# A graph-attention kernel: the last slot of every chunk fetched row by row by SyncE and ScalarE

**Profile.** One profiled execution on the slowest core, in us unless ns is written; L12 is line 12 of the kernel. 1 busy time (PEld: TensorE's weight loads), 2 busy tenths in 40 slices (PEclk: granted clock), 3 DMA queues, 4 the chain that ended last, 5 costly groups with the idle time before them and its releaser, 6 DMA issues.

```text
span 4084.3 us, 65801 instructions
## 1 busy us (share of the span) xinstructions
PE 3084.3 (76%) x13984; PEld 1830.7 (45%) x13984; DVE 3032.9 (74%) x4216; ACT 1311.8 (32%) x927; POOL 3050.7 (75%) x3222
## 2 busy tenths in 40 slices
PE   4205888888888888889888878888888888888800
PEld 4203545444545454545444544454444444554400
DVE  7357787877787878777878787878777877787753
ACT  3203333333333333333333333333333333333320
POOL 6777777777777777777777777777777777777757
PEclk7556787878788878787887887878778878878755
DMA  7604444444444444445444444444444444444434
GB/s 207 214 20 134 152 145 154 143 148 148 157 140 154 142 156 140 152 143 161 141 154 138 160 140 153 142 158 144 153 144 153 144 152 142 155 144 152 144 117 147
DMA packets 242811, 600.97 MB, mean 147 GB/s; under 512 B 127392, under 2 KB 152187, under 8 KB 225178
## 3 DMA queue, kind: packets, MB, share of 16 engines
q1 hardware_dynamic: 126470, 378.18, 25.9%
q0 software_dynamic: 104288, 216.72, 20.5%
q10 hardware_dynamic: 11700, 3.09, 0.5%
HBM read 360.01 MB, written 237.68 MB: 146 GB/s over the span
## 4 chain that ended last, share of the span: by engine, by line
POOL 52%; issue 22%; DVE 14%; DMA 4%; ACTq 3%; ACT 2%; PE 2%; SPq 1%; POOLq 0%; DVEq 0%
POOL rows L550 49%; DVE sums L1035 5%; DVE banks L1135 5%; ACTq L778 3%; POOL seeds L553 2%; DMA rows<-table,src_c 2%; DMA src_c<-in_src 1%; POOL dump L550 1%; PE banks L646 1%; ACT fade_w L795 1%; ACT dump L803 1%; DMA dump<-running,last_idx 1%; DVE arena L943 1%; PE banks L639 1%; DVE arena L951 0%
## 5 line engine op out<-in xcount | busy, mean ns | idle before, releaser
L550 POOL DMA_INDIRECT rows<-table,src_c x2912 | 2757.1, 947 | 892.9 <-issue 878.8
L706 PE MATMUL banks<-arena 128*128 128x512 bf16 (+1 forms) x10164 | 2260.0, 388 | 3.6 <-DVE arena L1064 3.2
L706 PEld LDWEIGHTS banks<-arena 128*128 128x128 bf16 x10164 | 1045.1, 104 | 1191.8 <-issue 331.8
L687 PE MATMUL banks<-wscore,feat_c 128*128 128x8 f32 x3250 | 675.2, 349 | 741.7 <-DVE banks L1135 720.4
L803 ACT ACTIVATE dump<-sums 128x3300 f32<-128x3300 f32 (+1 forms) x126 | 776.0, 6159 | 1417.1 <-DVE sums L1035 1417.1
L687 PEld LDWEIGHTS banks<-wscore,feat_c 128*128 128x128 f32 x3250 | 663.6, 315 | 797.3 <-DVE banks L1135 552.8
L1035 DVE TENSOR_TENSOR_SCAN sums<-fade_w,banks 128x1716 f32<-128x1716 f32 (+1 forms) x252 | 932.7, 3701 | 8.7
L1135 DVE TENSOR_TENSOR banks<-rows,banks 128x1650 f32<-128x1650 f32 (+2 forms) x252 | 761.9, 3024 | 0.0
L795 ACT ACTIVATE fade_w<-fade 128x3432 f32<-128x3432 f32 (+1 forms) x126 | 383.9, 3046 | 151.9 <-DVE fade L1125 151.9
L1096 DVE TENSOR_TENSOR att<-att,own 128x4 f32<-128x4 f32 x92 | 15.8, 172 | 457.5 <-DMA rows<-table,src_c 429.1
L787 ACT ACTIVATE expd<-expo 128x100 f32<-128x100 f32 (+1 forms) x126 | 36.0, 286 | 821.2 <-issue 512.5
(11 more groups left out here) (172 smaller groups left out, 1102.5 us busy)
## 6 DMA issues: line engine op xcount, KB each, us to landing
running<-dump SPq DMA_DIRECT2D x124, 1700.0 KB
feat_c<-in_feats SPq DMA_DIRECT2D x125, 832.0 KB
own<-table SPq DMA_DIRECT2D x6016, 0.5 KB
own<-table ACTq DMA_DIRECT2D x5760, 0.5 KB
rows<-table,src_c POOLq DMA_INDIRECT x2912, 2.5
rows<-in_x SPq DMA_DIRECT2D x21, 448.0 KB, 4.0
table<-arena SPq DMA_DIRECT2D x14, 462.0 KB, 5.2
out<-fade_w SPq DMA_DIRECT2D x14, 448.0 KB, 4.7
```

Source lines behind the costliest of these rows:

```text
L550: return pool.indirect_dma_start(to, None, rows_of, bass.IndirectOffsetOnAxis(ap=idx, axis=0))
L687: last = pe.matmul(banks[:, 7, SCORES + i * 2 * H:SCORES + (i + 1) * 2 * H], feat_c[:, b, i, :], wscore[:, :, :].rearrange("p a h -> p (a ...
L706: last = pe.matmul(spans_at[:, lo:hi], one_hot[:, 1 - b, g, :], parted[:, g, a, lo:hi], start=(g == 0 and a == 0), stop=(g == SPANS - 1 an ...
```

**Starting point.**

- median of 3 runs: 4084.4 us (4084.22 to 4085.09)
- the profiled execution's own time, and its span: 4086.06 us, 4084.3 us
- busy PE, DVE, ACT, POOL: 76%, 74%, 32%, 75% of the span
- gathers of table rows by GpSimd: 2912
- single-row fetches issued by SyncE, by ScalarE: 6016, 5760
- chain that ended last, by engine: POOL 52%, issue 22%, DVE 14%, DMA 4%, ACTq 3%

**Reference program.**

```python
h = (relu(layernorm(x)) @ W_node.T).reshape(N, 4, 32)     # per node
e = (edge_attr @ W_edge.T).reshape(E, 4, 32)              # per edge
att = sum(concat([h[src], h[tgt], e]) * a, axis=-1)       # per edge, 4 heads
att = where(att > 0, att, 0.2 * att)
m = maximum(segment_max(att, tgt), 0)
ex = exp(att - m[tgt])
denom = segment_sum(ex, tgt) + (E - deg) * exp(-m)
out = x + segment_sum(ex / denom[tgt] * h[src], tgt)
```

**Change tried.** Every chunk but the first and the last one has its slot 24 fetched row by row, and slot 23 lifted; before, one chunk of four had slot 24 lifted and none fetched. GpSimd thus gathers 23 slots in each chunk of the loop, where it had gathered 24, 23, 23, 23. SyncE fetches rows 0 to 63 of the next chunk's slot in two parts of 32 (one on each side of its store), and ScalarE rows 64 to 127 of the slot two chunks ahead in parts of 16 and 20 (before it empties the sums) and 28 (after). The buffer `own` has four places for three, one list of 128 addresses stands for each chunk, and `mask4`, used once at the end, moves into the arena for room.

```diff
-OWN_A_ROUND = 3
-HALF = 64
-A_STEP = OWN_A_ROUND * HALF // ROUND_OF
+PERIOD = 4
+BY_SP = 64
+BY_ACT = P - BY_SP
+SP_PARTS = ((0, 32), (32, 64))
+ACT_PARTS = ((0, 16), (16, 36), (36, 64))
...
-        own = sb("own", [P, OWN_A_ROUND, W])
+        own = sb("own", [P, ROUND_OF, W])
...
-        def own_of(t, r):
-            if isinstance(t, int) and (t == 2 or t >= T - 1):
-                return None
-            return r - 1 if r else None
+        def has_own(t, r):
+            return not (isinstance(t, int) and (t < 1 or t >= T - 1))
...
+        def by_pool(t, r):
+            return [*range(LIFT), *([] if has_lift(t) else [LIFT]), *([] if has_own(t, r) else [CHUNK - 1])]
...
-            def fetch_half(t, i, r, turn):                      # SyncE
-                if isinstance(t, int) and not ROUND_OF <= t < T - 1:
+            def fetch_part(t, part, r, turn):
+                of = (r + 1) % PERIOD
+                if (isinstance(t, int) and not 2 <= t < T - 2) or not has_own(t + 1, of):
                     return
...
-                at = r * A_STEP + i * (A_STEP // 2)
-                starts = pick(at, A_STEP // 2)
...
-                for start, (j, run) in zip(starts, places(at, A_STEP // 2)):
-                    fetch(start, j, run)
+                starts = pick(j * BY_SP + part[0], part[1] - part[0])
...
+                for run, start in enumerate(starts):
+                    fetch(start, j, part[0] + run)
 
             def load_fetch_store(t, b, before, r, turn):
                 load_chunk(t, b, before, r, turn)
-                fetch_half(t, 0, r, turn)
+                fetch_part(t, SP_PARTS[0], r, turn)
                 if not (isinstance(t, int) and t < 2):
                     store_running(t - 2)
-                fetch_half(t, 1, r, turn)
+                fetch_part(t, SP_PARTS[1], r, turn)
...
-                for c in range(CUT if last else lift_slot(r) if has_lift(t) else CHUNK if own_of(t, r) is None else CHUNK - 1):
+                for c in range(CUT) if last else by_pool(t, r):
                     gather(rows[:, b, c, :], table, src_c[:, b, c:c + 1]).then_inc(rows_in[b], 16)
...
             def weigh_fetch_empty(t, b, before, r, turn):       # ScalarE
                 exps(t, b)
                 widen(t, b)
-                fetch_half(t, 0, r, turn)
+                for part in ACT_PARTS[:-1]:
+                    fetch_part(t, part, r, turn)
                 empty(t, b, before, r, turn)
-                fetch_half(t, 1, r, turn)
+                fetch_part(t, ACT_PARTS[-1], r, turn)
```

More of the change, by code:

```diff
@@ L67, in gnn_kernel @@
     ROUNDS = T // ROUND_OF
-    OWN = ROUNDS * OWN_A_ROUND
     ROW_BYTES = 4 * W
@@ L71, in gnn_kernel @@
     LISTS = ROUNDS * ROUND_OF
-    assert T % ROUND_OF == 1 and 2 * HALF == P and LISTS <= P
+    assert T % ROUND_OF == 1 and LISTS <= P
     assert E == QP * QT * PIECE and RUN == T * CHUNK and T % 2 == 1 and N == KT * P and KT % (2 * GROUP) == 0
@@ L81, in gnn_kernel @@
     table_bytes = table.bitcast(mybir.dt.uint8).rearrange("n b -> (n b)")
-    own_ids = nc.dram_tensor("own_ids", (OWN, P), I32).ap()
+    own_ids = nc.dram_tensor("own_ids", (LISTS, P), I32).ap()
     lift_ids = nc.dram_tensor("lift_ids", (LISTS, P), F32).ap()
@@ L169, in gnn_kernel @@
         rows = sb("rows", [P, 2, CHUNK, W])
[L170 to L173, removed]
+        own_sp = sb("own_sp", [1, max(2 * P, ROUND_OF * BY_SP)], I32)
+        own_act = sb("own_act", [1, ROUND_OF * BY_ACT], I32)
+        own_f = sb("own_f", [P, LISTS])
+        own_t = sb("own_t", [LISTS, P], I32)
         lift_f = sb("lift_f", [P, LISTS])
@@ L236, in gnn_kernel @@
         ge = sb("ge", [P, 2, H])
-        mask4 = sb("mask4", [P, H, P])
+        mask4 = arena[:, PARTED:PARTED + H * P].rearrange("p (h q) -> p h q", h=H)
         tail_row = sb("tail_row", [P, RW])
@@ L287, in gnn_kernel @@
         hot_made, hot_used, masked, chosen_ready, lifted, lift_step = sem("hot_made"), sem("hot_used"), sem("masked"), sem("chosen_ready"), sem("lifted"), sem("lift_step")
-        own_in, queue_past = [pair(f"own_in{j}_") for j in range(OWN_A_ROUND)], sem("queue_past")
+        own_in, queue_past = [pair(f"own_in{j}_") for j in range(ROUND_OF)], sem("queue_past")
         gmax_diag, gmax_spread, tail_max, tail_scale, tail_scaled, tail_sums, tail_row_in, merged_ready, merged_out = (
@@ L323, in pairwise, with roundwise, in_twos @@
                     lagging(t, t % period, t // period)
[L325 to L331, removed]
+        def roundwise(eng, n, step, lagging=None, lag=1, after=0, period=PERIOD):
+            def in_twos(what):
+                return lambda t, r, turn: what(t, r % 2, period // 2 * turn + r // 2, r, turn)
+            pairwise(eng, n, in_twos(step), lagging and in_twos(lagging), lag, after, period)
         assert NG % 2 == 0
@@ L345, in slots_of, with has_lift @@
             return 0, CHUNK
-        def own_of(t, r):
-            if isinstance(t, int) and (t == 2 or t >= T - 1):
-                return None
-            return r - 1 if r else None
+        def has_own(t, r):
+            return not (isinstance(t, int) and (t < 1 or t >= T - 1))
+        def has_lift(t):
+            return not (isinstance(t, int) and (t < ROUND_OF - 1 or t >= T - 1))
+        def by_pool(t, r):
+            return [*range(LIFT), *([] if has_lift(t) else [LIFT]), *([] if has_own(t, r) else [CHUNK - 1])]
         def gathered(t, r, turn):
-            if r % 2:
-                return LIFT * (2 * turn + (r + 1) // 2) + 1
             if isinstance(t, int) and t == 0:
                 return CHUNK
-            both = LIFT + CHUNK - 1
-            return both * turn + (2 * CHUNK if r else 2 * CHUNK - LIFT + (1 if isinstance(t, int) and t == T - 1 else 0))
-        def has_lift(t):
-            return not (isinstance(t, int) and (t < ROUND_OF - 1 or t >= T - 1))
[L369 to L377, removed]
+            if r % 2:
+                return LIFT * (PERIOD // 2 * turn + (r + 1) // 2) + 1
+            return LIFT * (PERIOD // 2 * turn + r // 2) + CHUNK + 1 + (2 if isinstance(t, int) and t == T - 1 else 0)
         def flat(ap):
@@ L448, in fetch @@
             def fetch(start, j, run):
-                sp.dma_start(own_bytes[run:run + 1, j, :], table_bytes[None, bass.ds(start, ROW_BYTES)]).then_inc(own_in[j][run // HALF], 16)
+                sp.dma_start(own_bytes[run:run + 1, j, :], table_bytes[None, bass.ds(start, ROW_BYTES)]).then_inc(own_in[j][0 if run < BY_SP else 1], 16)
             def load_own(q):
-                sp.dma_start(own_sp[0:1, 0:OWN_A_ROUND * HALF].rearrange("p (j i) -> p j i", i=HALF),
-                             own_ids[None, bass.ds(q * OWN_A_ROUND, OWN_A_ROUND), 0:HALF]).then_inc(own_sp_in, 16)
+                sp.dma_start(own_sp[0:1, 0:ROUND_OF * BY_SP].rearrange("p (j i) -> p j i", i=BY_SP),
+                             own_ids[None, bass.ds(q * ROUND_OF, ROUND_OF), 0:BY_SP]).then_inc(own_sp_in, 16)
             def stage(i):
@@ L464, in _ @@
             load_lift(0)
-            sp.dma_start(own_sp[0:1, :].rearrange("p (j i) -> p j i", i=P), own_ids[None, 0:OWN_A_ROUND:2, :]).then_inc(own_sp_in, 16)
+            sp.dma_start(own_sp[0:1, 0:2 * P].rearrange("p (j i) -> p j i", i=P), own_ids[None, 1:3, :]).then_inc(own_sp_in, 16)
             for i in range(TABS):
@@ L482, in _ @@
                 for i, start in enumerate(pick(at, AT_ONCE)):
-                    fetch(start, (at + i) // P * 2, (at + i) % P)
-            load_own(1)
+                    fetch(start, 1 + (at + i) // P, (at + i) % P)
+            load_own(0)
             sp.wait_ge(run_seed_in, 16)
@@ L500, in load_chunk @@
                 at_least(sp, terms_ready, t - 1)
-                if r == ROUND_OF - 1 and not (isinstance(t, int) and t >= T - ROUND_OF):
-                    load_lift(turn + 1)
+                if r % ROUND_OF == ROUND_OF - 1 and not (isinstance(t, int) and t >= T - ROUND_OF):
+                    load_lift(PERIOD // ROUND_OF * turn + r // ROUND_OF + 1)
                 if not isinstance(t, int) or t >= 2:
@@ L506, in load_chunk @@
                 sp.dma_start(seed_c[:, b, :, :], seeds_v[:, bass.ds(t * (CHUNK * H), CHUNK * H)].rearrange("p (c h) -> p c h", h=H)).then_inc(seed_in[b], 16)
-            def fetch_half(t, i, r, turn):
-                if isinstance(t, int) and not ROUND_OF <= t < T - 1:
+            def fetch_part(t, part, r, turn):
+                of = (r + 1) % PERIOD
+                if (isinstance(t, int) and not 2 <= t < T - 2) or not has_own(t + 1, of):
                     return
-                if r == 0 and i == 0:
-                    sp.wait_ge(own_sp_in, 16 * (turn + 1))
+                j, q = of % ROUND_OF, PERIOD // ROUND_OF * turn + (r + 1) // ROUND_OF
+                if part == SP_PARTS[0] and (of in (0,) or isinstance(t, int) and t == 2):
+                    sp.wait_ge(own_sp_in, 16 * (q + 2))
                     sp.sem_inc(queue_past, 1)
```

(93 more changed lines are left out.)

**Outcome.** New time over old: 1.1166, so slower.

The changed kernel takes 4559.1 us (median of 4 runs, 4556.8 to 4565.4) against 4084.5 us before: 1.1166 times as long, 95% interval 1.1152 to 1.118, or 475 us more. That is slower, as forecast, and above the range of 4340 to 4485 us.

A forecast was written before the change was run, and what follows sets the result against it. GpSimd's gathers bound the kernel before, and SyncE's issue work was to bound it after: 119 chunks times 2.87 us add 342 us, making 4426 us. It predicted 4425 us, range 4340 to 4485, with chance 0.84 of slower.

The forecast's parts named there:

- GpSimd bounds the loop before, and a gather is worth 1.249 us: GpSimd in the loop: gathers issue one after the other, 1.249 us each; 31 fewer would save 39 us.
- Sixteen more fetches cost SyncE 6.5 us a chunk, which makes 31.9 us of work: SyncE, each chunk: 16 x 0.41 us added to 25.08 us, plus about 0.3 us for lists loaded once a round.
- The addresses of the second part: SyncE, after the store's issue: at the low end, their register loads hide behind 4.9 us; otherwise 0.08 us each.
- The first part's fetches: SyncE, each chunk: a fetch was put at 0.34 or 0.32 us, plus 0.08 us to load its address.
- the way to a faster kernel: SyncE's fetch price shrinks when more queue, 64 fit into GpSimd's 28.73 us, ending at 4046 us; chance of faster 0.12.
- SyncE becomes the bound, and GpSimd gets its source ids late: Head of each chunk: src_c queues behind SyncE's fetches, so GpSimd's gathers start late and the saved gather is idle time.
- The period is SyncE's work of 31.9 us: Each loop chunk: 31.9 us against 29.03 us, 2.87 us more over 119 chunks, 342 us in all.
- ScalarE has room: ScalarE, each chunk: 64 fetches at 0.32 us bring it close to full, with room where a chunk takes 31.9 us.
- some collisions: High end of the range: some more waiting where ScalarE and SyncE collide, up to 4485 us.

**Why the prediction went the right way and fell short.**

The main cause of the slower time is the issue work of SyncE: 16 more single-row fetches a chunk take it past the 28.73 us in which GpSimd does 23 gathers. Runs in which some of the rows were left unfetched show it. With 23 gathers a chunk and 48 rows fetched on each engine the kernel takes 4053.3 us (one run); with SyncE's 16 more alone 4495.3 us, 442 us longer; with ScalarE's 16 more alone 4190.4 us; with both, the change as made, 4559.1 us, against 4084.5 us before.

- *GpSimd bounds the loop before, and a gather is worth 1.249 us.* Right. With 48 fetches on each engine and the new slot layout the kernel takes 31 us less than before in its one run, near the 39 us reckoned for 31 gathers.
- *Sixteen more fetches cost SyncE 6.5 us a chunk, which makes 31.9 us of work.* Right in its sum: from the load of `src_c` to the end of the last fetch the mean went from 25.20 to 31.96 us, 6.76 us. The terms differ, and that they make up for each other is luck. The addresses of the second part cost nothing: from the store's issue to that part's first fetch 5.06 us passed before and 5.10 us after, which the prediction had only at its low end. The first part's fetches cost more than reckoned: 24 took 8.06 us in the mean and 32 take 11.47 us, 0.43 us for each one added where about 0.33 us was reckoned. The price of a fetch did not shrink with a longer queue, so the way to a faster kernel, through a price that was mostly waiting, fell.
- *SyncE becomes the bound, and GpSimd gets its source ids late.* Right: GpSimd's wait for them is 547.6 us in all, where it was 9.4 us, and SyncE's waits for VectorE's terms went from 411.5 to 49.8 us.
- *The period is SyncE's work of 31.9 us, with nothing between one chunk's last fetch and the next chunk's load.* This step failed. The term was set at zero and measures 1.09 us in the mean of four chunks: 3.08 us where SyncE's loop jumps back, and 0.24, 0.53 and 0.51 us in the others. 119 times 1.09 us is 130 us, and the miss is 4559 - 4426 = 133 us. Before, it hid in the rest of 2.6 to 6.6 us. Taking half of the jumps out (eight chunks in the body of the loop for four) gave back only some 9 of the 42 us reckoned for these jumps: SyncE's waits for VectorE's terms grew by 22 us, and its fetches and loads took 0.13 us longer a chunk. So the size of the idle part is measured, but most of the jump's share is not won by taking the jump out: a second limit, the wait for VectorE's terms, lies close behind SyncE's own work.
- *ScalarE has room.* Only roughly: with its 16 extra rows left out, and SyncE's kept, the kernel takes 4495.3 us, 64 us less than as changed. Two effects of ScalarE's fetches show in the traces: SyncE's first 32 fetches are 0.8 us slower beside them, and the source ids land late (last section). By the mean chunk, 32.61 us without the 16 and 33.05 us with them, 0.34 of the 0.44 us lie in SyncE's own work and 0.10 in its idle part; no run parted the two causes. The room was also smaller than it looked: with 64 fetches on ScalarE and 48 on SyncE a chunk takes 30.03 us, and ScalarE's issues head the chain. Even without that share the time lies above the forecast range of 4340 to 4485 us, whose high end left room for some collisions but none for an idle part of SyncE.

The Trainium skill, "DMA: Bandwidth & Descriptors", section "Issuing engines are not separate DMA queues", says that DMAs of all issuing engines run on the same 16 DMA engines and interleave, and that issuing from several saves only the time it takes to start them, usually small beside the DMA itself. The trace agrees on the first part: with 64 fetches on ScalarE the last packet of SyncE's load of source ids starts 8.80 us after the first, with 48 only 0.49 us. The time to start adds up here: 64 starts of 0.33 to 0.36 us are 22 of SyncE's 33 us a chunk.

**What to carry to other kernels.**

An engine that shows no busy time can still be full: count the issues and register loads of a DMA queue's engine per step, add the time that its loop takes to jump back, and compare the sum with the period of the engine that sets the pace, before giving it more. Work moved off the pacemaker pays only as far as the next engine has time to spare: here SyncE idled 3.9 us a chunk, of which about 0.95 us is needed anyhow (an estimate: 0.24 us each chunk, and 3.08 - 0.24 = 2.84 us for the jump once in four), against 6.8 us that were added to save 0.3 us on GpSimd. And where an engine fills up, what it issues for others, as the source ids here, comes late, so that a load that nobody waited for becomes part of the path that sets the time.

**What the runs showed of the hardware that was not expected.**

The jump back of SyncE's loop costs 2.4 to 3.0 us of "issue" each time (28 jumps in the changed kernel, 2.55 us in the median, and 2.54 us in the kernel before), in which nothing is waited for that the profile shows. The packet records hold more: in each of the 28 gaps lies one packet of 8192 bytes of the kind "instruction", which starts 0.9 to 1.4 us after the jump, and in the same stretches moved 10, 20 or 30 us later lies none. So the gap looks like a fetch of the code jumped to; no run kept the jump and took the fetch away, so this is argued.

A DMA's last pieces can be far behind the rest. One load of `src_c` is 128 packets of 100 bytes. In the packet records of the traces (600 to 3800 us, medians) the time from its first packet to its 120th and to its last one:

```
kernel                            to the 120th    to the last
before                               0.32 us         0.40 us
changed                              0.43 us         8.80 us
16 fewer on SyncE                    0.44 us         4.28 us
16 fewer on ScalarE                  0.39 us         0.49 us
16 fewer on both                     0.38 us         0.46 us
eight chunks in the loop's body      0.45 us         9.15 us
```

In the three kernels in which ScalarE fetches 64 rows exactly 8 of the 128 packets start over 2 us after the first, in every load of that stretch, and in the others none. So `src_c`, which in the chain of the kernel before landed 3.42 us after its issue, takes 11.62 us in the chain of the changed kernel:

```profile
2062.38 11.62 DMA src_c<-in_src
```

This lies on the way from a load of `src_c` over the gathers and VectorE's terms back to SyncE, whose load two chunks on waits for those terms; with ScalarE's 16 further fetches left out both the delay and SyncE's waits inside the loop are gone. Eight packets are one DMA engine's share of 128 among 16, so one engine, crowded by the single-row fetches, would explain it. The fetches' own records fit: each is one packet of 528 bytes, and ScalarE's packets, taken in order, start 8.4 us after their issue in the median of the changed kernel, 5.8 us with 16 fewer on SyncE, and 1.0 us before and with 16 fewer on ScalarE. The records do not name the engine, and no run moved the fetches to others, so this is argued and not shown. The Trainium skill, "DMA: Bandwidth & Descriptors", section "Why a DMA increments its semaphore by 16 and not by 1", says that a DMA issued by SyncE or ScalarE runs on the lowest-numbered of the 16 engines, as many as it uses. Copies that use one engine would then all share the same one. This fits these eight packets, though no run here shows the number.
